# Three score banks, one ring of scores for all that ACT reads, and the turned maxima copied by ACT

**Profiler page.** One profiled execution on the slowest core, in us unless ns is written; L12 is line 12 of the kernel. 1 busy time (PEld: TensorE's weight loads), 2 busy tenths in 40 slices (PEclk: granted clock), 3 DMA queues, 4 the chain that ended last, 5 costly groups with the idle time before them and its releaser, 6 DMA issues.

```text
span 771.1 us, 16016 instructions
## 1 busy us (share of the span) xinstructions
PE 707.6 (92%) x6500; PEld 222.0 (29%) x6500; DVE 687.5 (89%) x800; ACT 606.5 (79%) x1128; POOL 140.4 (18%) x115
## 2 busy tenths in 40 slices
PE   4489989999999899999999899999999999999993
PEld 2222222222222323332222323332222222222322
DVE  4887989999999787999999897899999999999577
ACT  4445868888888577788889677888888888888890
POOL 3464000000001133761000121944000110000000
PEclk9688999999999899999999999999999999999997
DMA  3505000000001100023001200005000210000020
GB/s 100 176 29 185 26 26 22 23 21 21 22 24 56 56 27 11 16 76 139 27 26 57 57 23 4 26 26 190 26 26 26 81 31 23 20 23 17 6 80 28
DMA packets 22061, 36.20 MB, mean 47 GB/s; under 512 B 5192, under 2 KB 9320, under 8 KB 21988
## 3 DMA queue, kind: packets, MB, share of 16 engines
q1 hardware_dynamic: 18068, 22.14, 9.3%
q0 software_dynamic: 3920, 13.04, 5.1%
HBM read 18.60 MB, written 16.11 MB: 45 GB/s over the span
## 4 chain that ended last, share of the span: by engine, by line
PE 57%; ACT 23%; DVE 13%; issue 5%; POOL 2%; DVEq 0%; POOLq 0%; ACTq 0%
PE ST L473 25%; PE PV L488 22%; ACT PT L632 20%; DVE NM L759 8%; ACT E L647 2%; PE MX L417 2%; PE XB L540 1%; PE PV L447 1%; PE XB L460 1%; DVE stats L833 1%; PE XB L565 1%; PE MX L473 1%; PE ST L537 1%; POOL ONN L1086 1%; PE XB L545 1%
## 5 line engine op out<-in xcount | busy, mean ns | idle before, releaser
L759 DVE TENSOR_REDUCE NM<-MX 128x1 f32<-128x1024 f32 x512 | 610.0, 1218 | 40.4 <-PE MX L417 31.3
L632 ACT ACTIVATE PT<-ST 128x512 f32<-128x512 f32 x1002 | 544.9, 596 | 116.4 <-PE ST L473 90.9
L417 PE MATMUL MX<-STK,STQ 62*128 62x512 bf16 x1024 | 354.4, 393 | 15.0 <-DVE NM L759 8.8
L473 PE MATMUL ST<-STQ,STK 64*128 64x512 bf16 x1002 | 349.4, 387 | 10.9 <-ACT PT L632 1.1
L488 PE MATMUL PV<-PT,VA 128*32 128x256 f32 x4096 | 328.8, 393 | 6.4 <-ACT E L647 6.4
L473 PEld LDWEIGHTS ST<-STQ,STK 64*128 64x128 bf16 x1002 | 88.7, 93 | 302.8 <-ACT PT L632 267.6
L488 PEld LDWEIGHTS PV<-PT,VA 128*32 128x32 f32 x4096 | 81.7, 108 | 141.1 <-issue 135.6
L417 PEld LDWEIGHTS MX<-STK,STQ 62*128 62x128 bf16 x1024 | 88.9, 93 | 29.0 <-DVE NM L759 20.2
L1073 POOL DMA_DIRECT2D ON<-head_sums x6 | 3.3, 549 | 305.7 <-DMA head_sums<-E 170.0
L1042 POOL TENSOR_TENSOR RN<-N,half_neg 128x64 f32<-128x64 f32 x4 | 42.2, 10559 | 31.5 <-ACT N L680 31.5
L647 ACT COPY E<-PV 128x512 f32<-128x512 f32 x32 | 18.8, 587 | 1.7 <-PE PV L488 1.7
(11 more groups left out here) (140 smaller groups left out, 289.2 us busy)
## 6 DMA issues: line engine op xcount, KB each, us to landing
STQ<-q_parts SPq DMA_DIRECT2D x62, 96.0 KB
STK<-k_parts SPq DMA_DIRECT2D x62, 96.0 KB
q_parts<-QB POOLq DMA_DIRECT2D x9, 256.0 KB, 2.9
q_parts<-QB POOLq DMA_DIRECT2D x3, 768.0 KB, 4.7
k_parts<-KB POOLq DMA_DIRECT2D x9, 256.0 KB, 3.0
k_parts<-KB POOLq DMA_DIRECT2D x3, 768.0 KB, 5.8
head_sums<-E SPq DMA_DIRECT2D x124, 18.0 KB
STQ<-NB SPq DMA_DIRECT2D x128, 2.0 KB
```

Of the source, the lines that this page charges most:

```text
L417: done = nc.tensor.matmul(MX[:, hh, here], STQ[rows, pm % BUFS, qt * 128:(qt + 1) * 128], STK[rows, pm % BUFS, here], start=True, stop=True)
L473: nc.tensor.matmul(score_bank(p, s, j), STK[rows, u, s * 128:(s + 1) * 128], STQ[rows, u, half * HALF:(half + 1) * HALF], start=True, stop ...
L632: nc.scalar.activation(PT[:, s % 2, j, :], score_bank(p, s, j), ACT.Exp)\
L759: nc.vector.tensor_reduce(NM[:, pm % 2, c:c + 1], MX[:, hh, :], AX.X, ALU.max, negate=True)\
```

**Old kernel.**

- median of 3 runs: 771.68 us (768.98 to 771.83)
- profiled execution, its own time: 772.91 us
- its span: 771.1 us
- granted clock of TensorE, mean: 0.97
- PE busy (matmuls): 707.6 us, 92%
- DVE busy: 687.5 us, 89%
- ACT busy: 606.5 us, 79%
- POOL busy: 140.4 us, 18%

**Computes.**

```python
x = x + attn(layernorm(x))            # softmax(q k^T / sqrt(8)) v, then Wo
y = layernorm(x)
q = heads(Wq, bq); k = heads(Wk, bk); v = heads(Wv, bv)       # of y
q_scaled = (q / norm(q) + query_embedding) * softplus(temperature)
h = softmax(q_scaled k^T / sqrt(8)) v
gates = softmax(h @ Wr.T + br); sw = softmax(h @ Ws.T + bs)
weight = 2 sw[0] * sw[0] + 2 sw[1] * 3 * sum(top 3 of gates)
x = x + (h * weight) @ Wp.T + bp
```

**Modification.** ST gets a third bank and XB is given up. All tiles that ACT reads (scores, the turned maxima, and the extra tiles t, q, n and k) take the three banks of ST in one numbered ring; the extra tiles that DVE reads (v, y, r and z) take the two buffers of MX in another. Each ring has one semaphore for written (`st_ready`, `mx_ready`) and one for read (`st_taken`, `mx_taken`). The turned maxima are copied twice by ACT at the start of step 5, as bf16 to NB and as float to the new SBUF tile TM; DVE, after the maxima of step 5, subtracts from SBUF alone. The maxima of pair 0 are still turned into MX and read by DVE. ACT's reads of extra tiles move behind the exponentials of the same step. Keys of the second layer go to KT first and are cast to KB from there by ACT; POOL, not DVE, subtracts for their remainder, and ACT's cast of the remainder comes 12 steps after the tile instead of 2. The four banks of the last pairs are given up; the scores there use the ring of three. Setup and last projections use the same banks under new names.

```diff
+ACT_KINDS, DVE_KINDS = ("t", "q", "n", "k"), ("v", "y", "r", "z")
+SCORE_BANKS = 3
+ST_USE, MX_USE = {}, {}
+
+
+def _number_banks():
+
+    def rows_of(pm, qt):
+        for hh in range(2):
+            MX_USE["row", pm, qt, hh] = len(MX_USE)
+
+    for qt in range(TILES):
+        rows_of(0, qt)
+    MX_USE["turn", 0] = len(MX_USE)
+    for qt in range(FIRST_AHEAD):
+        rows_of(1, qt)
+    for p in range(ALL_PAIRS):
+        for s in range(TILES):
+            if s == TURN_STEP and p + 1 < ALL_PAIRS:
+                ST_USE["turn", p + 1] = len(ST_USE)
+            for ahead, qt in due(p, s):
+                if p + ahead < ALL_PAIRS:
+                    rows_of(p + ahead, qt)
+            for j in range(4):
+                ST_USE["score", p, s, j] = len(ST_USE)
+            for extra in extra_at(p, s):
+                use = ST_USE if extra[0] in ACT_KINDS else MX_USE
+                use[extra] = len(use)
+
+
+_number_banks()
...
+        TM = sb("TM", [2 * TILES, 2, 128])
...
-        ST = ctx.enter_context(nc.psum_tensor("ST", [128, 2, HALF], F32))
+        ST = ctx.enter_context(nc.psum_tensor("ST", [128, SCORE_BANKS, HALF], F32))
         MX = ctx.enter_context(nc.psum_tensor("MX", [128, 2, 2 * HALF], F32))
         PV = ctx.enter_context(nc.psum_tensor("PV", [128, HALF], F32))
-        XB = ctx.enter_context(nc.psum_tensor("XB", [128, HALF], F32))
-
-        last_bank = [XB[:, :], MX[:, 1, HALF:], MX[:, 1, 0:HALF]]
-        pair_bank = [ST[:, 0, :], ST[:, 1, :], MX[:, 0, 0:HALF], MX[:, 0, HALF:], PV[:, :], *last_bank]
-
-        wide_bank = [ST[:, 0, :], ST[:, 1, :], MX[:, 0, 0:HALF], MX[:, 0, HALF:]]
...
-        def score_bank(p, s, j):
-            return wide_bank[j] if wide(p, s) else ST[:, j % 2, :]
+        def st_bank(use):
+            return ST[:, use % SCORE_BANKS, :]
+
+        def mx_bank(use):
+            return MX[:, use % 2, 0:HALF]
...
             def turn_maxima(pm):
-                pe.wait_ge(mx_taken, 2 * TILES * pm + 2 * TILES)
-                wait_read(last_tile(pm - 1, TURN_STEP, turning=True), pm)
-                nc.tensor.transpose(XB[0:2 * TILES, 0:128], NM[:, pm % 2, :], w["ident"]).then_inc(xb_full, 1)
+                pe.wait_ge(mx_taken, MX_USE["row", pm, TILES - 1, 1] + 1)
+                if pm == 0:
+                    to, full = mx_bank(MX_USE["turn", 0]), mx_ready
+                else:
+                    use = ST_USE["turn", pm]
+                    pe.wait_ge(st_taken, use - SCORE_BANKS + 1)
+                    to, full = st_bank(use), st_ready
+                nc.tensor.transpose(to[0:2 * TILES, 0:128], NM[:, pm % 2, :], w["ident"]).then_inc(full, 1)
+
+            def extra(kind, g, n):
+
+                if kind in ACT_KINDS:
+                    use = ST_USE[kind, g, n]
+                    pe.wait_ge(st_taken, use - SCORE_BANKS + 1)
+                    tile(kind, g, n, st_bank(use)).then_inc(st_ready, 1)
+                else:
+                    use = MX_USE[kind, g, n]
+                    pe.wait_ge(mx_taken, use - 1)
+                    tile(kind, g, n, mx_bank(use)).then_inc(mx_ready, 1)
             def scores(p, s, j):
                 u, half, hh = p % BUFS, j % 2, 1 - j // 2
                 rows = slice(HEAD_ROWS * hh, HEAD_ROWS * (hh + 1))
-                n = 4 * TILES * p + 4 * s + j
-                if not wide(p, s):
-                    wait(pe, exp_done, n - 1)
-                elif wide(*later(p, s, -1)):
-                    pe.wait_ge(exp_done, n - 3)
-                elif j < 2:
-                    pe.wait_ge(exp_done, n - 1)
-                nc.tensor.matmul(score_bank(p, s, j), STK[rows, u, s * 128:(s + 1) * 128],
+                use = ST_USE["score", p, s, j]
+                wait(pe, st_taken, use - SCORE_BANKS + 1)
+                nc.tensor.matmul(st_bank(use), STK[rows, u, s * 128:(s + 1) * 128],
                                  STQ[rows, u, half * HALF:(half + 1) * HALF],
                                  start=True, stop=True).then_inc(st_ready, 1)
...
+                    if s == TURN_STEP and p + 1 < ALL_PAIRS:
+                        take_turn(p + 1)
                     for j in range(4):
-                        n = 4 * step + j
-                        act.wait_ge(st_ready, n + 1)
+                        use = ST_USE["score", p, s, j]
+                        act.wait_ge(st_ready, use + 1)
                         if j == 0:
                             wait(act, pv_done, step - 1)
-                        nc.scalar.activation(PT[:, s % 2, j, :], score_bank(p, s, j), ACT.Exp)\
-                          .then_inc(exp_done, 1)
-                        if s == 0 and j == 3 and p > 0:
-                            copy_out(p - 1)
-                        if j == 1:
-
-                            for name, g, n, use in at_step(act_reads, p, s):
-                                act_extra(name, g, n, use)
+                        nc.scalar.activation(PT[:, s % 2, j, :], st_bank(use), ACT.Exp).then_inc(st_taken, 1)
+                    if s == 0 and p > 0:
+                        copy_out(p - 1)
+                    for kind, g, n in extra_at(p, s):
+                        if kind in ACT_KINDS:
+                            take_extra(kind, g, n)
                     for name, g, n in at_step(act_follow, p, s):
-                        act_extra(name, g, n)
+                        follow(name, g, n)
...
+            def take_turn(pm):
+
+                u, use = pm % 2, ST_USE["turn", pm]
+                src = st_bank(use)[0:2 * TILES, 0:128]
+                act.wait_ge(st_ready, use + 1)
+                wait(act, ld_m[u], 64 * (pm // 2))
+                wait(act, nm_ready, pm - 2)
+                nc.scalar.copy(NB[:, u, 0, :], src).then_inc(nm_act, 1)
+                nc.scalar.copy(TM[:, u, :], src).then_inc(st_taken, 1)
...
+            def take_extra(kind, g, n):
+
+                use = ST_USE[kind, g, n]
                 here = slice(n * HALF, (n + 1) * HALF)
-                layer = 1 if g < B else 2
-                if use is not None:
-                    act.wait_ge(xb_full, use + 1)
+                src = st_bank(use)
+                act.wait_ge(st_ready, use + 1)
+                if kind == "t":
+                    last = nc.scalar.copy(XNT[:, here], src)
+                elif kind == "q":
+                    if n == 0:
+                        act.wait_ge(main_stored, MAIN * (g - 1))
+                        act.wait_ge(rest_stored, REST * (g - 1))
+                    last = nc.scalar.activation(QT[:, here], src, ACT.Identity, bias=col["bq2"])
+                elif kind == "n":
+                    wait(act, rn_ready, 2 * (g - B))
+                    last = nc.scalar.copy(N2[:, :], src[:, 0:TILES * H])
+                else:
+                    act.wait_ge(k_rest, 2 * g)
+                    last = nc.scalar.activation(KT[:, here], src, ACT.Identity, bias=col["bk2"])
+                last.then_inc(st_taken, 1)
...
+                elif name == "k first":
+                    act_taken(act, "k", g, n)
+                    nc.scalar.copy(KB[:, 2, here], KT[:, here]).then_inc(k_first, 1)
...
+                    act_follow.setdefault(later(p, s, K_SECOND), []).append(("k second", g, n))
...
-            def split_maxima(pm, use):
+            def split_maxima(pm):
                 u = pm % 2
-                dve.wait_ge(xb_full, use + 1)
+                if pm == 0:
+                    use = MX_USE["turn", 0]
+                    src = mx_bank(use)[0:2 * TILES, 0:128]
+                    dve.wait_ge(mx_ready, use + 1)
+                    nc.vector.tensor_copy(NB[:, u, 0, :], src).then_inc(nm_first, 1)
+                    dve.wait_ge(nm_first, 1)
+                    nc.vector.tensor_tensor(NB[:, u, 1, :], src, NB[:, u, 0, :], ALU.subtract).then_inc(mx_taken, 1)
+                    return
+                dve.wait_ge(st_taken, ST_USE["turn", pm] + 1)
+                dve.wait_ge(nm_act, pm)
                 wait(dve, ld_m[u], 64 * (pm // 2))
-                nc.vector.tensor_copy(NB[:, u, 0, :], XB[0:2 * TILES, 0:128]).then_inc(nm_first, 1)
-                dve.wait_ge(nm_first, pm + 1)
-                nc.vector.tensor_tensor(NB[:, u, 1, :], XB[0:2 * TILES, 0:128], NB[:, u, 0, :], ALU.subtract)\
-                  .then_inc(nm_ready, 1)
+                nc.vector.tensor_tensor(NB[:, u, 1, :], TM[:, u, :], NB[:, u, 0, :], ALU.subtract).then_inc(nm_ready, 1)
             def pair(p):
                 for s in range(TILES):
-                    if s == TURN_STEP and p + 1 < ALL_PAIRS:
-                        split_maxima(p + 1, p + 1 + extras_before(p, s))
                     for ahead, qt in due(p, s):
                         if p + ahead < ALL_PAIRS:
                             maximum(p + ahead, qt)
+                    if s == TURN_STEP and p + 1 < ALL_PAIRS:
+                        split_maxima(p + 1)
+                    for kind, g, n in extra_at(p, s):
```

(223 more changed lines are left out.)

28 lines of the change are left out of this document (12 added, 16 removed).

**Effect.** New time over old: 0.976, so faster.

The changed kernel takes 752.67 us (median of 4 runs, 751.9 to 753.09) where the kernel before takes 771.09 us (4 runs, 768.98 to 771.83): a ratio of 0.976, 95% interval 0.974 to 0.979. The profiled span falls from 771.1 to 750.7 us.

A forecast was written before the change was run, and what follows sets the result against it. The loop through the late subtraction was taken to bound a pair: 14.3 + 0.2 + 3.2 + 1.6 + 0.7 = 20.0 us, against 20.3 before. A gain of 0.4 over some 30 pairs, 12 us, gave 760 us, range 744 to 780.

The forecast's parts named there:

- a third bank loosens the loop between PE and ACT: Score steps: ACT waits 0.26 us of 2.46 us for PE, held by only two banks; a third loosens this.
- the later subtraction closes a new loop over the shift loads: From a pair's start through maxima, subtraction and shift loads to the next pair's first maxima tile: 20.0 us a pair.
- first maxima tile after the pair's start: Last term of the new loop: the first maxima tile takes 0.7 us, an estimate.
- twelve maxima: First term of the new loop: DVE's twelve maxima from the pair's start take 14.3 us.
- subtraction and issue of the loads: Middle terms of the loop: DVE's subtraction from SBUF 0.2 us (an estimate), the shift loads' issue with its wait 3.2 us.
- landing: Shift loads arriving after issue: at most 3.1 us, half assumed, 1.6 us; at about 2.3 us the kernel takes 784 us.
- DVE alone: DVE's own work in a pair after the change: 16 x 1.19 + 0.2 = 19.2 us.
- The base: Length of a pair before the change: 20.3 us, from eighteen DVE instructions a pair and 151 in 170 us.
- 0.4 us a pair: Gain taken per pair, from between 0.3 and 1.0 us; over some 30 pairs it gives 12 us.
- The extra tiles and keys: Extra tiles and the longer path of the keys: taken as neutral, no time gained or lost.

**Why the prediction was right, and where its terms were off.**

The forecast was 760 us (744 to 780), by two opposite effects: a third bank loosens the loop between PE and ACT, and the later subtraction closes a new loop over the shift loads. 752.67 us was measured, and both effects were shown.

**The third bank is the main cause of the gain.** With two banks and everything else of the change, the kernel took 791.85 us and a step 2.45 us; with three banks 752.67 us and 2.21 us. In the kernel before, a step was 2.46 us, with ACT waiting 0.26 us in each for PE's next scores. With three banks and the two copies of the turned maxima left to DVE, ahead of the maxima of step 5 as before the change, the kernel took 748.38 us: the gain needs none of ACT's part.

What sets the step of 2.21 us now was not tried. That ACT's row shows no gap does not mean that ACT is full, since its records overlap. In the changed kernel one exponential lasts 0.59 us and two took 1.09 us together,

```profile
256.77 1.09 ACT L661 ACTIVATE PT<-ST 128x512 f32<-128x512 f32 x2 [0.89 <-PE ST L493]
```

so the second started 0.50 us after the first, while the sixteen in 8.99 us come every 0.56 us.

**The claim that the later subtraction closes a loop was right.** The next pair's first scores wait for loads issued after DVE's subtraction. In the trace of the changed kernel the subtraction starts at 141.62 us, the four loads are issued from 141.92 to 145.11 us, and PE starts at 146.28 us after standing 0.90 us; with two banks the profile puts the same wait, 0.91 us, down to these loads. With the subtraction put ahead of step 5's maxima, by that one move, the kernel took 734.17 us and a plain pair 18.44 instead of 18.96 us. Against three banks with DVE's own copies (748.38 us), giving the copies to ACT, with the turned tile in ST and not in MX, therefore pays 14 us when the subtraction comes first, and nothing when it comes late, as in the change (752.67 us). How much of the 14 us is the shorter work on DVE and how much the buffer of MX that the turned tile no longer holds was not tried apart.

**The terms of that loop's sum were mis-sized**, so that a plain pair was put at 20.0 us where 18.96 was measured. Row by row, the changed kernel's loop from one subtraction to the next (141.62 to 161.03 us, a pair of 19.41 us) and the following start at 165.24 us read:

```profile
141.62 0.27 DVE L829 TENSOR_TENSOR NB<-TM,NB 16x128 bf16<-16x128 f32 x1
141.82 4.60 DVE L812 TENSOR_REDUCE NM<-MX 128x1 f32<-128x1024 f32 x4
...
161.03 0.27 DVE L829 TENSOR_TENSOR NB<-TM,NB 16x128 bf16<-16x128 f32 x1
161.22 8.16 DVE L812 TENSOR_REDUCE NM<-MX 128x1 f32<-128x1024 f32 x7
161.32 2.76 SPq L355 DMA_DIRECT2D STQ<-NB  x4
...
165.24 0.37 PE L493 MATMUL ST<-STQ,STK 64*128 64x512 bf16 x1 [0.45 <-issue]
```

| term | forecast, us | measured, us |
|---|---|---|
| first maxima tile after the pair's start | 0.7 | 0.66 (146.28 to 146.94) |
| twelve maxima | 14.3 | 14.09 (146.94 to 161.03), 0.34 of it idle |
| subtraction and issue of the loads | 3.4 | 3.05 (161.03 to 164.08); 3.49 where the issue takes 3.19 |
| landing | 1.6 | 1.16 (164.08 to 165.24); 1.17 in the pair before |
| sum | 20.0 | 18.96 |

The landing was the largest error; it had only an upper bound of 3.1 us, and half of that was taken.

The forecast put a maximum at 1.19 us, from nine in a row in the kernel before, and DVE alone at 19.2 us a pair. Those nine were not limited by DVE alone. In the changed kernel four take 4.60 us (141.82 us); one record lasts 1.21 us and overlaps the next, so they come every 1.13 us. With the subtraction moved ahead, DVE shows no gap in a plain pair, and sixteen maxima and the subtraction take the 18.44 us of that pair. So DVE alone needs some 18.3 us a pair (16 x 1.13 + 0.2). Whether DVE or PE sets the 18.44 us is open: in that kernel the chain of work that ended last lies for 64% on PE and for 7% on DVE.

The base was too high as well. The forecast made 20.3 us a pair of 151 DVE instructions in 170 us, while plain pairs took 20.05 us before the change; measured from there, its loop of 20.0 us would have gained almost nothing. Loop and base were both too high, by 1.0 and by 0.25 us, so it is in part luck that 0.4 us a pair, or 12 us in all, came as near as it did to the measured 18.4 us. 1.09 us came in most plain pairs and 0.5 to 0.65 us in those with the longer wait.

**The extra tiles and keys were not neutral, as had been assumed.** The four pairs that lose against the kernel before cost 5.3 us. In two of them DVE's late subtraction runs into POOL's last subtraction for the keys. Timeline of the changed kernel there:

```profile
334.49 1.22 DVE L812 TENSOR_REDUCE NM<-MX 128x1 f32<-128x1024 f32 x1
...
334.83 2.15 POOL L1088 TENSOR_TENSOR KB<-KR,KB 128x1024 bf16<-128x1024 f32 x1
...
335.64 1.49 DVE L829 TENSOR_TENSOR NB<-TM,NB 16x128 bf16<-16x128 f32 x1
...
337.06 1.20 DVE L812 TENSOR_REDUCE NM<-MX 128x1 f32<-128x1024 f32 x1
```

There the subtraction takes 1.49 instead of 0.27 us, the loads go out that much later, and PE stands 1.6 us at the start of that pair. With the subtraction first the two pairs fell from 22.39 and 22.51 us to 19.56 and 19.55 us; as that also opens the loop, it does not price the meeting with POOL alone. The other two, the pairs with the outputs of the first layer, wait for POOL's product, which waits for loads of results; PE stood 3.0 us for it in one of them, 2.2 us before the change, and 2.8 and 2.0 us in the other. Why they lose was not tried.

**What to carry to other kernels.**

Where two engines hand tiles to each other and each shows a small gap in every step, count the banks first: here one more was worth more than the shorter work on DVE. When a result that others wait for is moved behind other work, follow its loads up to who waits for them, and issue it first where it costs nothing. The interval of an instruction is its own price only in a stretch where its engine never waits, and a row without a gap does not prove that: where the records of neighbours overlap, a short wait hides in the overlap (nine maxima before the change came every 1.19 us and showed none). Take the time from start to start, and the shortest that several rows share.

**What the runs showed of the hardware that was not expected.**

DVE's subtraction of 16 x 128 numbers takes 0.27 us with both inputs in SBUF and took 0.28 us with one in PSUM: the move to SBUF shortened nothing. Its cost in a row is less, 0.20 us from its start to the next one's (141.62 to 141.82 us).

A DVE instruction with two SBUF inputs took 1.49 us, five times its length, while POOL ran a subtraction from 334.83 to 336.98 us; it ended at 337.13 us. The same happened three more times in the changed kernel, once beside the same subtraction of POOL in the other of the two pairs, and twice, shorter, in the pairs just before them, beside the subtraction that the change gave to POOL:

```profile
313.39 2.28 POOL L1113 TENSOR_TENSOR KR<-KT,KB 128x512 f32<-128x512 f32 x2
...
314.93 0.88 DVE L829 TENSOR_TENSOR NB<-TM,NB 16x128 bf16<-16x128 f32 x1
...
492.07 0.87 DVE L829 TENSOR_TENSOR NB<-TM,NB 16x128 bf16<-16x128 f32 x1
...
511.99 2.15 POOL L1088 TENSOR_TENSOR KB<-KR,KB 128x1024 bf16<-128x1024 f32 x1
...
512.76 1.52 DVE L829 TENSOR_TENSOR NB<-TM,NB 16x128 bf16<-16x128 f32 x1
```

The maximum from 334.49 us, which reads PSUM and overlaps the first of these POOL instructions, took 1.22 us, no more than elsewhere. The Trainium skill, "SBUF — State Buffer", section "SBUF: two separate sides", says that DVE and GpSimd share a port pair as an exclusive lock, that a DVE instruction with two SBUF inputs needs it against a GpSimd one that reads SBUF, and that whichever starts first holds it for its whole instruction while the other blocks. The trace agrees: in the rows shown with their POOL instruction, DVE's ended 0.14 to 0.15 us after POOL's. No run here moved POOL's instruction alone.
